# Dense attention without the barrier ahead of it, with partial value products and four-deep x and result tiles

### What does this kernel compute?

```python
def _L0_attn_a_ref(X, Wq, bq, Wk, bk, Wv, bv):
    Q = jnp.einsum('nsd,ed->nse', X, Wq) + bq
    K = jnp.einsum('nsd,ed->nse', X, Wk) + bk
    V = jnp.einsum('nsd,ed->nse', X, Wv) + bv
    scores = jnp.einsum('nqd,nkd->nqk', Q, K) / scale
    causal = jnp.triu(jnp.ones((S, S), dtype=bool), k=1)
    scores = jnp.where(causal, -jnp.inf, scores)
    weights = jax.nn.softmax(scores, axis=-1)
    return jnp.einsum('nqk,nkd->nqd', weights, V)
...
x = x + _L0_attn_a_ref(_layernorm(x, axis=-1), ...)
x = x + _L0_ffn_ref(_layernorm(x, axis=-1), ...)
x = x + _L0_attn_b_ref(_layernorm(x, axis=-1), ...)
x = x + _L0_ffn_ref(_layernorm(x, axis=-1), ...)
```

### What does the change do?

`ln_project` ends, for this attention, with waits of TensorE, ScalarE, VectorE and SyncE for the projections and their evictions; GpSimd takes no part in them. `dense_attention` uses GpSimd no more: the zero fills are gone, and each value product is made over the query columns that its key tile reaches. x and result tiles are four each, x is loaded four chunks ahead, TensorE waits for the addition instead of the store before it reuses its accumulator, and there are two `a_PT`.

```diff
--- before.py
+++ after.py
@@ -256,8 +256,9 @@
     nc, sem, cT = K.nc, K.sem, K.c
     st = contextlib.ExitStack()
     iscale = 1.0 / 32.0
-    xtile = K.sb(st, "a_xt", [128, 2 * 512], F32)
-    rtile = K.sb(st, "a_rt", [128, 2 * 512], F32)
+    NR = 4
+    xt = [K.sb(st, "a_xt", [128, 512], F32) for _ in range(NR)]
+    rt = [K.sb(st, "a_rt", [128, 512], F32) for _ in range(NR)]
     S_sb = [K.sb(st, "a_Ssb", [128, T], F32) for _ in range(2)]
     t8 = [K.sb(st, "a_t8", [128, 8], F32) for _ in range(2)]
     nmax = [K.sb(st, "a_nm", [128, 1], F32) for _ in range(2)]
@@ -265,20 +266,19 @@
     rcol = [K.sb(st, "a_r", [128, 1], F32) for _ in range(2)]
     Pb = [K.sb(st, "a_P", [128, T], BF16) for _ in range(2)]
     Pm = [K.sb(st, "a_Pm", [128, T], BF16) for _ in range(2)]
-    PT = K.sb(st, "a_PT", [128, 16 * 512], BF16)
+    PT = [K.sb(st, "a_PT", [128, 16, 512], BF16) for _ in range(2)]
     ps_s = [K.ps(st, "a_S", [128, 512]) for _ in range(3)]
     ps_av = [K.ps(st, "a_av", [128, 512]) for _ in range(2)]
     smm, sev, smax = sem["da_score"], sem["da_evict"], sem["da_max"]
     snm, sexp, snorm = sem["da_negmax"], sem["da_exp"], sem["da_norm"]
-    str_, sfill, sav = sem["da_transpose"], sem["da_fill"], sem["da_av"]
+    str_, sav = sem["da_transpose"], sem["da_av"]
     sadd = sem["da_add"]
-    sx = [sem["da_x0"], sem["da_x1"]]
-    sst = [sem["da_st0"], sem["da_st1"]]
+    sx = [sem["da_x%d" % k] for k in range(NR)]
+    sst = [sem["da_st%d" % k] for k in range(NR)]
 
     pieces = [0]
     for qt in range(16):
         pieces.append(pieces[-1] + qt // 4 + 1)
-    fills = [6 * qb for qb in range(5)]
 
     def pe_scores(qt):
         t = nc.tensor
@@ -303,15 +303,15 @@
     def pe_values(qb):
         t = nc.tensor
         t.wait_ge(str_.h, str_.at(64 * (qb + 1)))
-        t.wait_ge(sfill.h, sfill.at(fills[qb + 1]))
         for c in range(NCH):
             f = qb * NCH + c
             if f >= 2:
-                t.wait_ge(sst[f % 2].h, sst[f % 2].at(16 * (f // 2)))
+                t.wait_ge(sadd.h, sadd.at(f - 1))
             for kc in range(4 * (qb + 1)):
-                done = t.matmul(ps_av[c % 2][:],
+                j0 = max(0, kc - 4 * qb) * 128
+                done = t.matmul(ps_av[c % 2][:, j0:512],
                                 Vt[:, kc * D + c * 128:kc * D + (c + 1) * 128],
-                                PT[:, kc * 512:(kc + 1) * 512],
+                                PT[qb % 2][:, kc, j0:512],
                                 start=(kc == 0), stop=(kc == 4 * (qb + 1) - 1))
             done.then_inc(sav.h, 1)
 
@@ -373,12 +373,11 @@
         v = nc.vector
         for c in range(NCH):
             f = qb * NCH + c
-            o = (c % 2) * 512
             v.wait_ge(sav.h, sav.at(f + 1))
-            v.wait_ge(sx[f % 2].h, sx[f % 2].at(16 * (f // 2 + 1)))
-            if f >= 2:
-                v.wait_ge(sst[f % 2].h, sst[f % 2].at(16 * (f // 2)))
-            v.tensor_tensor(rtile[:, o:o + 512], ps_av[c % 2][:], xtile[:, o:o + 512],
+            v.wait_ge(sx[f % NR].h, sx[f % NR].at(16 * (f // NR + 1)))
+            if f >= NR:
+                v.wait_ge(sst[f % NR].h, sst[f % NR].at(16 * (f // NR)))
+            v.tensor_tensor(rt[f % NR][:], ps_av[c % 2][:], xt[f % NR][:],
                             ALU.add).then_inc(sadd.h, 1)
 
     def dve():
@@ -400,60 +399,60 @@
     def sp_transpose(qt):
         s = nc.sync
         s.wait_ge(snorm.h, snorm.at(2 * qt + 2))
-        if qt // 4:
-            s.wait_ge(sav.h, sav.at(NCH * (qt // 4)))
+        if qt // 4 >= 2:
+            s.wait_ge(sav.h, sav.at(NCH * (qt // 4 - 1)))
         j = qt % 4
         if qt:
             s.wait_ge(str_.h, str_.at(16 * qt))
-        s.dma_start(PT.ap().rearrange("p (c j) -> p c j", j=512)
-                    [:, 0:qt + 1, j * 128:(j + 1) * 128],
+        s.dma_start(PT[qt // 4 % 2][:, 0:qt + 1, j * 128:(j + 1) * 128],
                     Pm[qt % 2][:, 0:128 * (qt + 1)], transpose=True).then_inc(str_.h, 16)
+
+    def sp_x(f):
+        s = nc.sync
+        qb, c = f // NCH, f % NCH
+        if f >= NR:
+            s.wait_ge(sadd.h, sadd.at(f - NR + 1))
+        s.dma_start(xt[f % NR][:], x_src[c * 128:(c + 1) * 128, qb * 512:(qb + 1) * 512]
+                    ).then_inc(sx[f % NR].h, 16)
 
     def sp_rows(qb):
         s = nc.sync
         for c in range(NCH):
             f = qb * NCH + c
-            o = (c % 2) * 512
-            rows, cols = slice(c * 128, (c + 1) * 128), slice(qb * 512, (qb + 1) * 512)
-            if f >= 2:
-                s.wait_ge(sst[f % 2].h, sst[f % 2].at(16 * (f // 2)))
-            s.dma_start(xtile[:, o:o + 512], x_src[rows, cols]).then_inc(sx[f % 2].h, 16)
             s.wait_ge(sadd.h, sadd.at(f + 1))
-            s.dma_start(x_dst[rows, cols], rtile[:, o:o + 512]).then_inc(sst[f % 2].h, 16)
+            s.dma_start(x_dst[c * 128:(c + 1) * 128, qb * 512:(qb + 1) * 512], rt[f % NR][:]
+                        ).then_inc(sst[f % NR].h, 16)
+            if f + NR < 32:
+                sp_x(f + NR)
 
     def sp():
+        for f in range(NR):
+            sp_x(f)
         for qt in range(1, 16):
             sp_transpose(qt - 1)
             if qt % 4 == 0:
                 sp_rows(qt // 4 - 1)
         sp_transpose(15)
         sp_rows(3)
-        for k in range(2):
-            nc.sync.wait_ge(sst[k].h, sst[k].at(256))
-
-    def pool():
-        g = nc.gpsimd
-        for qb in range(4):
-            if qb:
-                g.wait_ge(sav.h, sav.at(NCH * qb))
-            for j in range(4):
-                for kc in range(qb * 4 + j + 1, 4 * (qb + 1)):
-                    g.memset(PT[:, kc * 512 + j * 128:kc * 512 + (j + 1) * 128],
-                             0.0).then_inc(sfill.h, 1)
+        for k in range(NR):
+            nc.sync.wait_ge(sst[k].h, sst[k].at(16 * 32 // NR))
 
     pe()
     act()
     dve()
     sp()
-    pool()
     smm.n += pieces[16]
     sev.n += pieces[16]
-    for x, k in ((smax, 16), (snm, 16), (sexp, 16), (snorm, 32), (str_, 256), (sfill, 24),
-                 (sav, 32), (sadd, 32), (sx[0], 256), (sx[1], 256), (sst[0], 256),
-                 (sst[1], 256)):
+    for x, k in ((smax, 16), (snm, 16), (sexp, 16), (snorm, 32), (str_, 256), (sav, 32),
+                 (sadd, 32)):
         x.n += k
+    for k in range(NR):
+        sx[k].n += 16 * 32 // NR
+        sst[k].n += 16 * 32 // NR
     nc.all_engine_barrier()
     st.close()
+
+
 
 
 def ln_project(K, kind, x_src, sink):
@@ -693,6 +692,14 @@
     act()
     pe()
     dve()
+    if kind == "a":
+
+        for e in (nc.tensor, nc.scalar, nc.vector, nc.sync):
+            e.wait_ge(smm.h, smm.at(96))
+            e.wait_ge(sevq.h, sevq.at(64))
+            e.wait_ge(sevv.h, sevv.at(32))
+    else:
+        nc.all_engine_barrier()
     for x, k in ((xld, 64), (bld, 48), (scast, 16), (ssq, 16), (sst, 16), (sdv, 4 * ND),
                  (sac, 8), (smm, 96), (sevq, 64), (sevv, 32)):
         x.n += k
@@ -700,7 +707,6 @@
         wld[i].n += 16
         if stores:
             so[i].n += (64, 64, 256)[i]
-    nc.all_engine_barrier()
     st.close()
```

### Where does the old version spend its time?

One profiled execution on the slowest core, in us unless ns is written; L12 is line 12 of the kernel. 1 busy time (PEld: TensorE's weight loads), 2 busy tenths in 40 slices (PEclk: granted clock), 3 DMA queues, 4 the chain that ended last, 5 costly groups with the idle time before them and its releaser, 6 DMA issues. The chain is left out here.

```text
span 6744.4 us, 63995 instructions; the slowest of 8 cores (6645.7 to 6744.4 us)
## 1 busy us (share of the span) xinstructions
PE 3885.6 (58%) x18320; PEld 1642.6 (24%) x18320; DVE 3704.3 (55%) x4741; ACT 2389.2 (35%) x3440; POOL 1685.5 (25%) x1129
## 2 busy tenths in 40 slices
PE   4635478888989976122112111121126888889899
PEld 1312133333333433000000000000002333333333
DVE  3212334333344324898999999999934334343332
ACT  2211344444554323333323322222214444444441
POOL 0000000000000101556556655666620000000000
PEclk9868789999999988555555555555558999999988
DMA  4854355455444453122212222222231433444434
GB/s 105 97 93 111 82 134 148 134 140 151 145 148 144 135 152 87 35 52 55 48 41 56 54 44 49 51 57 46 41 105 60 131 109 123 150 141 144 153 101 135
DMA packets 594453, 671.92 MB, mean 100 GB/s; under 512 B 428800, under 2 KB 443136, under 8 KB 585728
## 3 DMA queue, kind: packets, MB, share of 16 engines
q0 software_dynamic: 79472, 334.66, 19.0%
q1 hardware_dynamic: 514640, 333.17, 18.6%
HBM read 565.87 MB, written 110.10 MB: 100 GB/s over the span
## 5 line engine op out<-in xcount | busy, mean ns | idle before, releaser
L1337 PE MATMUL f_pb<-f_h,f_w 128*128 128x512 bf16 x5632 | 1348.2, 398 | 129.9 <-ACT f_h L1461 38.8
L766 PE MATMUL b_ps<-b_K,b_Q 64*128 64x512 bf16 (+3 forms) x640 | 139.3, 504 | 1563.7 <-ACT b_S L842 1361.9
L918 DVE MAX8 b_top<-b_R 128x8 f32<-128x384 f32 (+15 forms) x768 | 951.1, 1280 | 0.1
L945 POOL TENSOR_SCALAR b_keep<-b_S,b_top 128x384 bf16<-128x384 f32 (+15 forms) x256 | 772.4, 3017 | 636.2 <-DVE b_top L918 569.3
L1631 DVE SCALAR_TENSOR_TENSOR f_ag<-f_pb,f_b,f_gt 128x512 bf16<-128x512 f32 x352 | 261.7, 750 | 1017.2 <-PE f_pb L1337 1016.5
L1337 PEld LDWEIGHTS f_pb<-f_h,f_w 128*128 128x128 bf16 x5632 | 567.7, 102 | 864.0 <-issue 337.0
L1751 POOL DMA_DIRECT2D f_w<-c_w x352 | 186.8, 531 | 2289.6 <-PE f_pb L1337 2190.8
L1349 PE MATMUL f_pb<-f_ag,f_w 128*128 128x512 bf16 x2816 | 660.6, 389 | 31.1 <-DMA f_w<-c_w 22.0
L911 DVE MATCH_REPLACE8 b_R<-b_top,b_R 128x128 f32<-128x128 f32 (+15 forms) x512 | 649.2, 1275 | 0.0
L948 POOL TENSOR_TENSOR b_P<-b_P,b_keep 128x384 bf16<-128x384 bf16 (+15 forms) x256 | 574.3, 2243 | 38.3 <-POOL b_keep L945 0.5
L842 ACT ACTIVATE b_S<-b_ps 128x1024 f32<-128x1024 f32 (+7 forms) x384 | 286.7, 770 | 687.8 <-POOL b_P L948 557.5
(11 more groups left out here) (174 smaller groups left out, 5027.0 us busy)
## 6 DMA issues: line engine op xcount, KB each, us to landing
f_w<-c_w POOLq DMA_DIRECT2D x352, 512.0 KB, 4.6
f_w<-c_w POOLq DMA_DIRECT2D x128, 704.0 KB, 5.4
f_wq<-c_wqkv SPq DMA_DIRECT2D x48, 1024.0 KB, 5.8
c_w<-f_w POOLq DMA_DIRECT2D x44, 512.0 KB, 27.8
f_f<-x_A SPq DMA_DIRECT2D x32, 512.0 KB, 7.6
f_C<-f_ro SPq DMA_DIRECT2D x64, 256.0 KB, 5.3
f_f<-f_C SPq DMA_DIRECT2D x32, 512.0 KB, 6.1
f_xr<-x_A SPq DMA_DIRECT2D x64, 256.0 KB, 5.0
```

Of the source, the lines that this page charges most:

```text
L918: v.max(out=L[p][h][:, 8 * r:8 * r + 8], in_=R[p][h][:, 0:W]).then_inc(ssel.h, 1)
L945: q.tensor_scalar(keep[:, 0:W], S[g % 3][h][:, 0:W], L[p][h][:, 31:32], None, ALU.is_ge).then_inc(skp.h, 1)
L1337: done = t.matmul(psB[c % 2][:], w1[k % 4][:, sh, dc, :], h2[:, dc, :], start=(dc == 0), stop=(dc == NCH - 1))
```

### How long did it take before?

| what | before |
|---|---|
| time, median of 3 runs (lowest to highest) | 6739.77 us (6727.26 to 6907.74) |
| the profiled execution: its time, and the span of its slowest core, 7 | 6746.08 us, 6744.4 us |
| spans of all cores | 6645.7 to 6744.4 us |
| busy, share of the span | PE 58%, DVE 55%, ACT 35%, POOL 25% |
| mean granted TensorE clock of the cores | 0.781 to 0.790 |
| core 7: first score product of dense attention starts | 404.27 us |
| core 7: first and last value product start | 419.2 us, 645.2 us |
| core 7: first load of the feed-forward stage issued | 653.37 us |
| core 7: GpSimd issues the conversions | 207.71 to about 223 us |
| a conversion DMA of 512 KB (22 of them), of 704 KB (8): median to landing | 91.5 us, 163.5 us |
| an x tile load, a result store of 256 KB: median to landing | 4.1 us, 3.5 us |
| a transpose into `a_PT`: median to landing | 3.2 us |

### What happened to the run time?

Faster: a run takes 1.5% less time than it did.

The changed kernel took 6643.86 us (median of 4 runs, 6637.87 to 6652.36). Against the kernel before, measured beside it, the ratio is 0.9848, with a 95% interval of 0.9801 to 0.9896: 1.5% faster, about 100 us.

A forecast was written before the change was run, and what follows sets the result against it. It took the barrier held by GpSimd's conversions and the value loops' DMA round as the bounds; 90 us of loops and 50 of barrier make 140, so 6740 less 140 is 6600 us, range 6535 to 6660.

The forecast's parts named there:

- The loops: Value loops: the DMA round sets the pace; eight chunks fall to about 17, 22 and 27 us, saving 90 us in all.
- The zero fills: GpSimd's zero fills, dropped by the change: they cost nothing before, so dropping them saves nothing.
- The barrier: After the projections: of TensorE's 116.0 us wait 50 us come back, as scores and most of the first block run early.
- rival case: Transposes' small packets each wait behind a large conversion packet; only 10 us of barrier, 85 of loops saved; within 2%: 0.46.

### Why was the prediction right about the loops and wrong about the barrier?

The main cause of the measured outcome is the value loops, and in them the load of x. Before, SyncE issued the load for a chunk only after the addition of the chunk ahead of it, so load (4.1 us to land at the median), addition (0.7 us) and issue (0.4 us) stood in a chain; on the slowest core a chunk took 5.6 us. With that load alone moved ahead in the kernel before, the summed loops fell from 148.1 to 89.6 us and the feed-forward stage began 50 us earlier; with the whole change the loops took 62.1 us and it began 78 us earlier (mean of the cores). The whole gain of the changed kernel lies behind the start of the values: its first value product came at 416.5 us, the kernel before's at 415.9.

**The loops: right.** The prediction said that the DMA round set the pace and not TensorE, that the loops would fall to about what TensorE needs, and that 90 us would go. The slowest core's eight chunks took 12, 19 and 28 us in the last three blocks, 17, 22 and 27 having been forecast (the second block came out shorter, with TensorE's granted clock at 1.00 in its loop and not the 0.79 of before), and its feed-forward stage began 93.5 us earlier; the mean core's, 78 us. The zero fills were said to cost nothing, and no wait of the kernel before names them.

**The barrier: this step failed.** The prediction took 50 of the 116.0 us of standing at GpSimd's barrier as won, since "the scores and most of the first block will run early". It got 3, and these are not clear of the spread: with the barrier put back into the changed kernel the feed-forward stage began at 593.5 us against 590.5 by the mean of the cores, and on five of the eight it began earlier with the barrier than without. Only the scores and, at best, one transpose were done early, which left 7.1 us in place of 17.0 between the last conversion packet and the first value product; and the conversions themselves took 199.0 us in place of 191.3, since the first four x loads, 1 MB, now went beside them. The wait had been at the barrier, but its cause was the DMA engines full of conversions, and the transposes need those same engines. With most of the conversions cut, the changed kernel started its values at 302.8 us and took 6525.3 us; so about 110 us was the most that an early start could bring, if the transposes had passed unhindered.

**How the size was missed.** The prediction read the feed-forward stage's transposes, 2.5 us at the median and 12.3 at worst beside conversions, and took that for the price of crowding. Those conversions are issued one at a time, with weight loads between them; here 30 lay in the queue at once. It had what was needed for a better figure in its own rival case: a small packet behind each large one. In the trace before, the stretch from 300 to 404 us holds 432 conversion packets of 22 and 32 KB, 27 on each engine at some 3 to 4.7 us each, and the four transposes are 80 packets on each engine; at one or two turns between two large packets 27 don't suffice. The rival was priced at 6645 us; the kernel took 6643.86 us. Its mechanism is in the main what the runs show; that it agrees to 1 us is luck, since its 10 us of barrier came as some 3 and its 85 us of loops as 93 on the slowest core. In the changed kernel SyncE's queue got a packet through every 2.6 us on an engine; with the same bytes converted in 4 KB packets, every 0.9 us, and the values began 25 us earlier.

**What the prediction left out.** The x loads, issued ahead to shorten the loops, stand in SyncE's queue in front of the first transposes. With these four loads put behind the transposes the values began at 400.5 us in place of 416.5, and that kernel took 6626.41 us. Some 12 of these 16 us are the loads': the conversions took 191.2 us in place of 199.0, and their end left 3.3 us to do in place of 7.1; the other 4 lie ahead of the first conversion packet, where the two kernels are the same. And the stretches between the blocks grew from 70.3 to 76.4 us in all: TensorE, quicker through the values, waits there for maximum, exponential, normalisation and transposes.

**The slowest core.** By the start of the feed-forward stage the mean core gained 78 us, the one that set the time before 93.5. In the kernel before the loops' sum differed between cores from 128.2 to 170.7 us (core 7: 157.9): 157.9 us and more on the four cores where an x load took 4.1 to 4.6 us to land at the median, 137.8 us and less on the four where it took 3.0 to 3.3. In the changed kernel it went from 58.9 to 67.3 us (core 7: 59.9), although its loads took 4.5 to 5.7 us. So a chain of transfers passes every slow one on, and the metric is the worst core. The forecast of the loops was made on the slowest core's rows and was right for it.

From the feed-forward stage's first product to the end the mean core took 6017 us before and 6033 after; in the other kernels here this figure was 6007 to 6030 us. So 16 us of the mean core's gain is not seen at the end of that profile, but the spread of the figure between runs is as large, and it isn't shown to come from the change.

The sum was 90 us of loops and 50 us of barrier, 140 us. On the slowest core 93.5 us came by the start of the feed-forward stage, some 3 of them by the barrier, and about 100 us were measured in the time. That is 1.5%, where the forecast had given the better chance to over 2%.

### What carries over to other kernels?

When engines stand at a barrier, ask what the engine that comes last is waiting for. If it is DMA traffic, and the next stage's first step needs the DMA engines too, the wait only moves; count the small packets of that step on one engine and multiply by somewhat over half the time of a large packet in the other queue (here each took 2.4 to 3.8 us beside packets of 3 to 4.7 us). A loop that goes load, compute, store in one queue is often cured by the order of one load alone, before any further buffers; and loads moved ahead are to be put behind whatever small transfer the next step waits for, since in a stretch in which the DMA engines are full they also lengthen the stretch (8 us for 1 MB here).

### What did the runs show of the hardware?

- Conversions from DRAM to DRAM with a cast moved in packets of 22 and 32 KB, a 32 KB one holding its engine for about 4.7 us; beside them a 2 KB or 256 B packet of SyncE's queue got through every 2.4 to 3.8 us on an engine. With 4 KB packets it was 0.9 us at the same conversion rate (5.33 MB in 50 us against 5.24). The Trainium skill, page "DMA: Bandwidth & Descriptors", section "SWDGE vs HWDGE vs iDMA", has a packet at 4096 B or less by preference; here a plain contiguous pattern made packets eight times that, and the measurement decides.
- Four x loads of 256 KB beside the conversions made these last 199.0 us in place of 191.2 (mean of the cores), two of them 194.6 us.
- A barrier that GpSimd took part in ended some 2 us after its last conversion's data had moved, though the issuing had ended 180 us before: at 404.2 us with the last packet at 402.2 in the kernel before, and about 2 us after it again where the barrier was put back (399.5 us, the last packet at 397.5).
